# Cross-attention with SiLU: scores pass by pass over three bank pairs, values two turns behind

### What does this kernel compute?

```python
# q: (16, 1024, 16)   k, v: (16, 77, 16)   mask: (1024, 77)
w = silu(q @ k.T / 4) * mask        # (16, 1024, 77)
o = w @ v                           # (16, 1024, 16)
x = layernorm(x + merge_heads(o) @ Wo)
```

### What was edited?

Scores of a turn are issued pass by pass over four heads, on four row groups, instead of unit by unit; a ring of three bank pairs (banks 0 to 5) replaces the four single banks; the value sums go to a ring of banks 6 and 7 and are issued two turns behind the scores instead of one; six weight buffers, all in one region, replace four. TensorE waits for all evacuations of the two old rings ahead of the stage and for those of the new rings after it. VectorE copies a value bank out one unit later.

```diff
-AT_SLOTS = 4
+AT_SLOTS = 6
...
         def at(k):
-            return atN if k % AT_SLOTS == 3 else atR[:, k % AT_SLOTS]
+            return atR[:, k % AT_SLOTS]
...
-        atR = r(31744, 3, 2, NC, parts=S2)
-        atN = XN[0:S2].rearrange("p t d -> p (t d)")[:, 0:2 * NC].rearrange("p (e n) -> p e n", e=2)
+        atR = r(28672, AT_SLOTS, 2, NC, parts=S2)
...
+        SS = ring("silu_bank", [PS[:, 2 * i:2 * i + 2, :] for i in range(3)])
+        SO = ring("values_bank", [bk[6], bk[7]])
...
-            def silu_scores(k):
-
-                n = k // (4 * DC)
-                m, heads = pair_heads(k)
-                banks = []
-                for _ in heads:
-                    if g.claim(A):
-                        pe.wait_ge(A.free, g.space(A))
-                    banks.append(g.bank(A))
-                for i, (w, q) in enumerate(((0, qH), (0, qL), (1, qH))):
-                    for s, j in zip(banks, heads):
-                        rows = slice(32 * (j // 2), 32 * (j // 2) + 32)
-                        ins = mm(s[0:S2], kbP[rows, w, m, j], q[rows, m, NC * n:NC * n + NC], start=(i == 0), stop=(i == 2))
-                ins.then_inc(A.full, 2)
+            def silu_scores(i):
+
+                n = i // (2 * DC)
+                units = []
+                for k in (2 * i, 2 * i + 1):
+                    if g.claim(SS):
+                        pe.wait_ge(SS.free, g.space(SS))
+                    units.append((g.bank(SS),) + pair_heads(k))
+                for p, (w, q) in enumerate(((0, qH), (0, qL), (1, qH))):
+                    for s, m, heads in units:
+                        for e, j in enumerate(heads):
+                            rows = slice(32 * (j // 2), 32 * (j // 2) + 32)
+                            ins = mm(s[0:S2, e], kbP[rows, w, m, j], q[rows, m, NC * n:NC * n + NC], start=(p == 0), stop=(p == 2))
+                        if p == 2:
+                            ins.then_inc(SS.full, 1)
...
-            for k in range(0, SILU_UNITS + 2, 2):
-                if k < SILU_UNITS:
-                    silu_scores(k)
-                    silu_scores(k + 1)
-                if k >= 2:
-                    silu_out(k - 2)
-            mark("xout", V)
-            pe.wait_ge(V.free, g.total(V))
...
+            pe.wait_ge(A.free, g.total(A))
+            pe.wait_ge(V.free, g.total(V, marks["q"][DC - 1]))
+            for i in range(SILU_UNITS // 2 + 2):
+                if i == 1:
+                    pe.wait_ge(V.free, g.total(V))
+                if i < SILU_UNITS // 2:
+                    silu_scores(i)
+                if i >= 2:
+                    silu_out(i - 2)
+            pe.wait_ge(SS.free, g.total(SS))
+            pe.wait_ge(SO.free, g.total(SO))
...
             for k in range(SILU_UNITS):
                 n = k // (4 * DC)
-                dve.wait_ge(A.free, g.total(A, marks["silu"][0] + 2 * (k + 1)))
+                dve.wait_ge(SS.free, k + 1)
                 tt(at(k), at(k), maskN[:, NC * n:NC * n + NC].unsqueeze(1).to_broadcast([S2, 2, NC]), ALU.mult).then_inc(masked, 1)
-                if k % 4 == 2 and k > 4:
+                if k % 4 == 3 and k > 4:
                     heads_out(k // 4 - 1)
```

More of the change, by code:

```diff
@@ L717, in _ @@
                     ins = pe.transpose(s[0:LRK, P * j:P * j + P], uW[:, 4 * i + j].bitcast(F32), ident[:])
[L718 to L721, removed]
-                    ins.then_inc(A.full, 2)
+                ins.then_inc(A.full, 1)
             pe.wait_ge(kb_split, 1)
             slot = [None]
-            mark("silu", A)
-            def silu_scores(k):
-                n = k // (4 * DC)
-                m, heads = pair_heads(k)
-                banks = []
-                for _ in heads:
-                    if g.claim(A):
-                        pe.wait_ge(A.free, g.space(A))
-                    banks.append(g.bank(A))
-                for i, (w, q) in enumerate(((0, qH), (0, qL), (1, qH))):
-                    for s, j in zip(banks, heads):
-                        rows = slice(32 * (j // 2), 32 * (j // 2) + 32)
-                        ins = mm(s[0:S2], kbP[rows, w, m, j], q[rows, m, NC * n:NC * n + NC], start=(i == 0), stop=(i == 2))
-                ins.then_inc(A.full, 2)
@@ L751, in silu_out @@
+            def silu_out(i):
+                if i % 2 == 0:
+                    if g.claim(SO):
+                        pe.wait_ge(SO.free, g.space(SO))
+                    slot[0] = g.bank(SO)
+                pe.wait_ge(masked, 2 * i + 2)
+                for k in (2 * i, 2 * i + 1):
+                    m, heads = pair_heads(k)
                     for e, j in enumerate(heads):
                         c = 32 * (j // 2)
-                        ins = mm(slot[0][c:c + 32, :], vpad0[:, 8 * m + j], at(u)[:, e], start=(j % 2 == 0), stop=(j % 2 == 1))
@@ L754, in silu_out @@
-                if k % 4 == 2:
-                    ins.then_inc(V.full, 1)
-            assert g.job(A) % 2 == 0
-            for k in range(0, SILU_UNITS + 2, 2):
-                if k < SILU_UNITS:
-                    silu_scores(k)
-                    silu_scores(k + 1)
-                if k >= 2:
-                    silu_out(k - 2)
-            mark("xout", V)
-            pe.wait_ge(V.free, g.total(V))
+                        ins = mm(slot[0][c:c + 32, :], vpad0[:, 8 * m + j], at(k)[:, e], start=(j % 2 == 0), stop=(j % 2 == 1))
@@ new lines, in silu_out @@
+                if i % 2 == 1:
+                    ins.then_inc(SO.full, 1)
+            pe.wait_ge(A.free, g.total(A))
[8 more added lines that the diff above has]
+            pe.wait_ge(SS.free, g.total(SS))
@@ L1076, in _ @@
             sp.dma_start(maskI, a["maskT"]).then_inc(ld_mask, 16)
-            sp.wait_ge(V.full, g.total(V, marks["xout"][0]))
+            sp.wait_ge(SO.full, NH * DC)
             sp.dma_start(wqkv1, a["qkv1T"].rearrange("(c p) n -> p c n", p=P)).then_inc(ld_wqkv1, 16)
@@ L1207, in _ @@
                 rstd_unit()
-            pool.wait_ge(V.full, g.total(V, marks["xout"][0]))
+            pool.wait_ge(SO.full, NH * DC)
             pool.memset(projp, 0.0).then_inc(projp_zero, 1)
@@ L1402, in _ @@
                 act.wait_ge(A.full, g.take(A))
-                act.activation(uS[0:LRK, 4 * P * i:4 * P * i + 4 * P], g.bank(A)[0:LRK], ACT.Copy).then_inc(A.free, i + 1)
-            g.take(A)
+                act.activation(uS[0:LRK, 4 * P * i:4 * P * i + 4 * P], g.bank(A)[0:LRK], ACT.Copy).then_inc(A.free, 1)
             for k in range(SILU_UNITS):
[L1406 to L1409, removed]
+                act.wait_ge(SS.full, g.take(SS))
+                act.activation(at(k), g.bank(SS)[0:S2], ACT.Silu, scale=DK ** -0.5).then_inc(SS.free, 1)
             evac_T(0)
@@ L1767, in heads_out @@
                 n, m = i // DC, i % DC
-                dve.wait_ge(V.full, g.take(V))
-                dve.tensor_copy(oTx[:, m, NC * n:NC * n + NC], g.bank(V)).then_inc(V.free, 1)
+                dve.wait_ge(SO.full, g.take(SO))
+                dve.tensor_copy(oTx[:, m, NC * n:NC * n + NC], g.bank(SO)).then_inc(SO.free, 1)
             for k in range(SILU_UNITS):
                 n = k // (4 * DC)
-                dve.wait_ge(A.free, g.total(A, marks["silu"][0] + 2 * (k + 1)))
+                dve.wait_ge(SS.free, k + 1)
                 tt(at(k), at(k), maskN[:, NC * n:NC * n + NC].unsqueeze(1).to_broadcast([S2, 2, NC]), ALU.mult).then_inc(masked, 1)
-                if k % 4 == 2 and k > 4:
+                if k % 4 == 3 and k > 4:
                     heads_out(k // 4 - 1)
```

### What does the profiler show before the change?

The page is one execution under the profiler, slowest core; times in us unless marked ns, Lnnn a source line. Parts: engine busy times, 40 slices in busy tenths (PEclk is TensorE's granted clock), DMA queues, the critical chain, the costliest instruction groups (busy, mean ns, idle before and its releaser), DMA issues.

```text
span 485.5 us, 7059 instructions; the slowest of 8 cores (480.1 to 485.5 us)
## 1 busy us (share of the span) xinstructions
PE 401.3 (83%) x2728; PEld 285.5 (59%) x2728; DVE 299.5 (62%) x613; ACT 208.0 (43%) x431; POOL 116.6 (24%) x129
## 2 busy tenths in 40 slices
PE   1999989688998898989769699697999765576994
PEld 1568786465665688722257489576444443465883
DVE  5699978577676278756485788887022538512333
ACT  2476422666656000455206560288988203221300
POOL 3460100378676331000020033263000004001000
PEclk9999999899999599865598899798799867958998
DMA  7920070000000000000101000000000059700000
GB/s 201 301 85 0 0 217 1 1 2 2 1 8 1 1 1 5 22 2 0 35 31 23 1 0 1 0 1 3 1 1 1 0 106 272 246 0 1 0 2 22
DMA packets 17963, 19.42 MB, mean 40 GB/s; under 512 B 6402, under 2 KB 15277, under 8 KB 17930
## 3 DMA queue, kind: packets, MB, share of 16 engines
q1 hardware_dynamic: 16042, 16.34, 11.7%
q10 hardware_dynamic: 1888, 2.63, 1.9%
HBM read 18.71 MB, written 0.26 MB: 39 GB/s over the span
## 4 chain that ended last, share of the span: by engine, by line
PE 50%; DVE 19%; issue 12%; ACT 7%; POOL 6%; DMA 4%; SPq 1%; POOLq 0%; DVEq 0%; ACTq 0%
PE PS L418 25%; PE PS L882 4%; PE PS L870 4%; PE PS L626 3%; DMA R<-in_fside_dram 2%; POOL R L1172 2%; ACT R L1364 2%; DVE R L1786 2%; PE PS L753 2%; PE PS L739 2%; DMA R<-in_xT_dram 2%; PE PS L610 2%; DVE nm L1672 2%; DVE st L1517 2%; PE PS L588 2%
## 5 line engine op out<-in xcount | busy, mean ns | idle before, releaser
L1128 POOL TENSOR_TENSOR rstd<-ve,nhalf 128x2 f32<-128x2 f32 x21 | 15.7, 748 | 167.0 <-DVE ve L1524 167.0
L1364 ACT ACTIVATE R<-PS,nm 128x256 f32<-128x256 f32 x80 | 36.8, 473 | 27.6 <-DVE nm L1672 24.6
L1172 POOL TENSOR_TENSOR R<-R,rs 128x1024 f32<-128x1024 f32 x20 | 37.6, 1894 | 34.6 <-DVE rs L1679 34.6
L418 PE MATMUL PS<-R 128*128 128x256 f32 (+1 forms) x168 | 42.0, 411 | 3.6 <-issue 2.9
L418 PEld LDWEIGHTS PS<-R 128*128 128x128 f32 x168 | 33.7, 202 | 10.8 <-issue 5.0
L1689 DVE COPY R<-PS 128x512 f32<-128x512 f32 x40 | 27.3, 688 | 14.4 <-PE PS L610 14.2
L1672 DVE TENSOR_REDUCE nm<-PS 128x4 f32<-128x1024 f32 x20 | 24.4, 1225 | 17.2 <-PE PS L588 9.9
L1463 ACT ACTIVATE R<-PS 128x1024 f32<-128x1024 f32 x32 | 32.5, 1023 | 5.0 <-PE PS L870 3.0
L610 PE MATMUL PS<-ident,R 128*128 128x128 f32 x160 | 27.5, 298 | 5.3 <-POOL R L1172 5.3
L626 PE MATMUL PS<-R 128*64 128x128 f32 x320 | 27.7, 296 | 3.1 <-DVE R L1689 3.0
L1273 ACT ACTIVATE XT<-PS 128x512 fp32r<-128x512 f32 x12 | 7.0, 595 | 51.6 <-PE PS L433 51.6
(11 more groups left out here) (271 smaller groups left out, 880.2 us busy)
## 6 DMA issues: line engine op xcount, KB each, us to landing
R<-in_K_rwkv_dram SPq DMA_DIRECT2D x2, 1024.0 KB, 12.7
R<-in_V_rwkv_dram SPq DMA_DIRECT2D x2, 1024.0 KB, 13.9
R<-in_wqkv_l_dram SPq DMA_DIRECT2D x3, 512.0 KB, 11.9
R<-in_fside_dram SPq DMA_DIRECT2D x2, 616.0 KB, 9.3
X<-in_x_dram SPq DMA_DIRECT2D x4, 256.0 KB, 5.3
R<-in_xT_dram SPq DMA_DIRECT2D x1, 1024.0 KB, 9.6
R<-in_w_fcT_dram SPq DMA_DIRECT2D x1, 1024.0 KB, 9.7
R<-in_w_projT_dram SPq DMA_DIRECT2D x1, 1024.0 KB, 12.1
```

The source lines that it names most:

```text
L418: ins = mm(dst, lhsT, rhs, start=(first and i == 0), stop=(last and i == len(pairs) - 1))
L1172: pool.tensor_tensor(E[:, i % 2, h:h + 4], E[:, i % 2, h:h + 4], rs[:, i % 2, h:h + 4].unsqueeze(2).to_broadcast([P, 4, KEYS]), ALU.mult). ...
L1364: ins = act.activation(E[:, i % 2, x], s[:, e, j], ACT.Exp, bias=nm[:, i % 2, x:x + 1], accum_out=sm[:, i % 2, x:x + 1])
```

### How long did it take before?

| | |
|---|---|
| time, median of 2 runs | 486.02 us (485.4 to 486.65) |
| the profiled execution, its time | 487.23 us |
| its span, slowest core (6) | 485.5 us |
| spans of the 8 cores | 480.1 to 485.5 us |
| TensorE matmul busy | 401.3 us, 83% |
| VectorE busy | 299.5 us, 62% |
| ScalarE busy | 208.0 us, 43% |
| GpSimd busy | 116.6 us, 24% |

### What did the forecast say?

The prediction took TensorE at clock 0.50 to bound the stretch from first score matmul to first output projection. Steady turns 2.5, filling 1.0 and end 0.4 us gave 3.9 us: 486.0 to 482.1 us, range 478.4 to 485.8.

### Faster or slower?

The kernel now needs 1.4% less time.

The changed kernel took 479.82 us (median of 11 runs; the kernel before, beside it, 486.19 us). The ratio is 0.986, with a 95% interval of 0.9837 to 0.9882: 1.4% faster, about 6.8 us; the two medians are 6.4 us apart. In some executions, whatever the kernel, the cores of a die have a lower granted clock and the time is some per cent longer, and the ratios leave those out. The profiled execution fell from 487.23 to 480.95 us, and the span of its slowest core from 485.5 to 479.2 us.

What follows compares the result with a forecast made beforehand.

Steps and rivals of the forecast that it cites:

- TensorE at half clock bounds the stage: First score matmul to first output projection: TensorE, busy 7.08 of 7.50 us at clock 0.50, binds, not ScalarE or VectorE.
- The steady turn: Score turns once the pipeline is full: every one should take 3.38 us, 0.42 us less on average.
- VectorE binds should the clock rise: Alternative for the same stretch: at clock 1.0 VectorE limits with about 22 us of work, time near 478 us.
- four row groups issued side by side add nothing: Score matmuls: those ready together already took about 1.5 us, so the new issue order gains nothing below that.
- The sum: Whole kernel: savings together 3.9 us, nearly all on the chain that sets the end, 486.0 to 482.1 us.
- The steady part: Six turns in the middle: 0.42 us less on average each, 2.5 us in all.
- short and long turns alternating: Score turns of the kernel before: periods of 3.38 and 4.21 us, alternately, the long ones with 0.42 us waiting for a mask.
- The end: Last turns before the output projection: 2.28 us of mask wait saved, 1.9 us of values added, 0.4 us gained.
- a wait of 2.28 us: Last value turn: the 2.28 us TensorE waits for the last mask goes.
- further turn: After the last scores: a third turn of values follows and costs 1.9 us.
- the filling of the pipeline: First turns: one activation less is waited for, about 1.0 us gained.

### Why was the prediction right, and where its terms were off?

The stage is the stretch from the first score matmul to the first output projection. It has eight turns, each the scores of four heads and, a turn or two later, their product with the values.

**That TensorE at half clock bounds the stage: right.** The steady turn was forecast at 3.38 us and came out at 3.36, with TensorE busy 7.50 of 7.50 us at a granted clock of 0.50. The proof is the one core of the changed kernel whose clock stayed at 1.00 until 4.1 us before the end of the stage. Busy time by stretch, core 3 of the changed kernel:

```profile
206.00:213.50 7.50, 5.93 (x68) 2.08 (x72) 7.50 (x7) 6.77 (x8) 0.00 (x0) 1.00 0.00 0
213.50:221.00 7.50, 6.23 (x68) 1.72 (x60) 7.50 (x9) 6.50 (x8) 0.00 (x0) 1.00 0.00 0
```

There VectorE is the one without a gap. Turns take 2.12 us until its backlog holds them up, and the stage takes 24.6 us instead of 29.2. The prediction had named this case, that VectorE binds should the clock rise, and it appeared on one core of eight.

**The main cause of the measured gain: a deeper pipeline between TensorE and ScalarE.** At a like clock the stage fell from 34.8 to 29.15 us, and with a pause of that length put back at its end no gain was left to be seen (stage 34.9 us, time 1.005 of that before, interval 0.994 to 1.015). With two bank pairs for the scores instead of three the stage took 32.5 to 33.1 us, because scores and two activations then take turns (3.67 us each turn). With three pairs but values one turn behind it took 31.8 us, 2.1 us of it the wait for the first masks and the values of turn 0 between the scores of turns 1 and 2. With both undone it took 33 us. Each part needs the other, and together they are worth 3.9 of the 5.65 us.

**The other 1.8 us are not the depth.** They stayed when both parts were undone: about 1 us before turn 2 starts, 0.2 us in the steady turns and 0.6 us at the end. ScalarE has to load its SiLU table, 1.28 us; before, the load stood behind the first scores, and in the changed kernel it runs beside them, which brought the first SiLU 1.1 us nearer to the first matmul. The load runs beside the scores in every variant of the changed kernel, so neither the third pair, nor the lag, nor the order of the scores moved it. In the trace of the kernel before, ScalarE has a separate wait for the scores ahead of the load (202.34 us on core 5), and in the changed kernel it has none there. Its SiLU used to give back two single banks and now gives back one pair; that this took the separate wait away is likely, but was not tried. The end of the stage in the kernel before, timeline of core 5:

```profile
230.44 1.22 DVE L1774 TENSOR_TENSOR R<-R 77x1024 f32<-77x1024 f32 x1 [1.86 <-ACT R L1409]
231.58 0.68 DVE L1769 COPY R<-PS 128x512 f32<-128x512 f32 x1
232.18 1.21 DVE L1774 TENSOR_TENSOR XN<-XN,R 77x1024 f32<-77x1024 f32 x1
```

VectorE's copy of a value bank stood between the last two masks. The change moved it behind them, a move that was not tried alone. At half clock, with two pairs or three and with the values one turn behind or two, the stretch from the start of the last scores to the projection then took 7.86 us, where it had taken 8.47.

**That four row groups issued side by side add nothing: right.** With the scores issued unit by unit again (all three passes of two heads, then those of the next two) the kernel kept all its gain, 0.985 of the time before, and turns stayed at 3.37 us. The score matmuls of two units, on four row groups, overlapped by themselves. "TensorEngine Tiling (Array Packing)" of the Trainium skill says, under Key Properties, that different tiles can load weights and multiply in parallel; the trace agrees, with four score matmuls in 0.46 us at full clock, as long as two took before.

**The sum: 3.9 us forecast, about 5.2 us found at a like clock, 6.8 us in the time.** The 479.82 us lie 1.4 us above the lower bound of the range, and errors of both signs went into the sum. The steady part was put at 2.5 us, 0.42 over six turns, and measured 1.7 us over the five periods from turn 2 on (18.55 to 16.81 us). It rested on short and long turns alternating, 3.38 and 4.21 us, but the five were 3.38, 3.72, 3.86, 3.38 and 4.21. The end was put at 0.4 us and measured 0.6, and that is luck in part: the prediction took it from a wait of 2.28 us saved by the lag less a further turn of values, but with the values one turn behind the wait was back (1.34 us), the further turn was gone, and the end took 7.86 us as well. What the timelines show in its place is the moved copy. The term that was mis-sized most is the filling of the pipeline, put at 1.0 us. It measured 3.3 us to the start of turn 2 (7.80 to 4.48 us). That the first matmul comes 0.43 us later, which takes some of it back, was not in the sum. Two things were left out of the filling. The prediction charged the third value turn at the end but did not credit the one missing at the start: the values of turn 0 had stood between the scores of turns 1 and 2 for 1.9 us. And the table load moved beside the first scores, 1.1 us.

**The rest, in the one profiled execution, is the clock, and the slowest core gets least of it.** On core 7, the slowest, the clock fell one turn later than on most (6.9 us after its first score matmul, 3.5 us on core 1), so its stage was 27.8 us: 7.0 us less than before, with a start 1.1 us later and 0.4 us less behind the stage. Together that is the 6.3 us between the two spans. Behind the stage the same instructions ran faster on most cores, though not on that one. Busy time by stretch of the changed kernel, core 1, a part of the stretch from the projection to the end and then all of it:

```profile
372.00:383.00 11.00, 4.55 (x21) 3.59 (x22) 6.24 (x14) 0.66 (x2) 1.01 (x2) 0.98 0.44 91
...
230.73:469.90 239.17, 189.60 (x1236) 141.67 (x1236) 128.70 (x273) 101.38 (x148) 37.02 (x50) 0.89 0.14 38
```

The same stretch on its slowest core, 7:

```profile
234.53:479.20 244.67, 194.04 (x1236) 144.86 (x1236) 128.91 (x273) 101.61 (x148) 37.45 (x50) 0.86 0.13 37
```

And in the kernel before, core 6:

```profile
240.43:485.50 245.07, 194.64 (x1236) 145.27 (x1236) 128.83 (x273) 101.41 (x148) 37.63 (x50) 0.86 0.13 37
```

The number of instructions is the same, 1236 matmuls, and the clock differs: 0.89 against 0.86. Where core 1 had 0.98 from 372 to 383 us, core 3 had 0.69 in the 11 us as far behind its projection (370 to 381). Five of eight cores of the changed kernel needed 239.2 to 240.4 us for this stretch, none did before, and the time is that of the slowest core, so little of it arrives. What a high clock saved in the stage was lost again here: core 3 took 24.6 us for the stage and 243.9 us behind it, 268.5 together, and core 1 took 29.15 and 239.17, 268.3 together. On another chip the stretch took 239.0 to 251.3 us in variants of the changed kernel, whatever their stage, so a single time or a single core does not tell a few us of gain from this. Why the clock falls there on some cores and not on others, with the same work, stays open.

### What carries over to other kernels?

Count a lag by walking through the first and the last turns, not by the steady turn alone: a consumer moved one turn back leaves a hole at the start as well as a turn at the end, and in a stage of eight turns that weighs more than the steady gain. Before adding buffers, name the loop they open. Here scores and two activations took turns at 3.67 us with two bank pairs, whatever the lag, and the lag was worth 2.65 us only with the third pair. Order matmuls on separate row groups as the code reads best; here they overlapped anyway when their banks were free together. A term of a sum can fit for another reason than the one it was written for: undo the part that is credited with it, and see whether it goes.

### What did the runs show of the hardware?

The granted clock stayed at 0.50 through a stretch in which TensorE had no gap. Core 1 of the changed kernel, busy time by stretch:

```profile
213.50:221.50 8.00, 8.00 (x52) 1.82 (x52) 6.59 (x7) 4.25 (x5) 0.00 (x0) 0.50 0.00 0
```

On core 3 the same instructions ran at 1.00 from 206 to 221 us, with TensorE busy 12.16 of 15.00 us. So either level lasts on this work. On core 1 the clock fell at 205.1 us, while TensorE waited for ScalarE between turns 1 and 2, and came back at 235.8 us, under the 128-row matmuls behind the stage; core 3 went through the same waits without falling. "TensorE: Matmul & The Clock Gate" of the Trainium skill says in Part 1 that the array is throttled by default and activity releases it; in this stage, at 8.00 of 8.00 us busy, it did not.

The same page says in Part 3 that matmuls start and end in program order. The kernel with its scores issued unit by unit does not look so: eight matmuls on the high part of q and four on the low part, issued as two blocks of six, show as four, four and four, at 217.03, 217.54 and 217.97 us. The ends of matmuls are modelled in this profile, but these are starts, and the scores of the turn were over in 1.5 us. In program order the second unit could not have started before the last pass of the first, 0.94 us later, which by this estimate makes 2.4 us. Here the measurement decides.
